# A two-layer vision block on one Trainium2 core: spectral buffers that swap roles, expert work taken batch by batch, contiguous weights, another split of the scattered writes, another order on GpSimd

**Trace summary.** The page is one execution under the profiler, slowest core; times in us unless marked ns, Lnnn a source line. Parts: engine busy times, 40 slices in busy tenths (PEclk is TensorE's granted clock), DMA queues, the critical chain, the costliest instruction groups (busy, mean ns, idle before and its releaser), DMA issues. The chain is left out here.

```text
span 9373.1 us, 126584 instructions
## 1 busy us (share of the span) xinstructions
PE 7630.5 (81%) x30318; PEld 4652.1 (50%) x30318; DVE 6866.7 (73%) x12520; ACT 6034.7 (64%) x10599; POOL 4418.4 (47%) x3798
## 2 busy tenths in 40 slices
PE   6899999999999997988888878988978888882200
PEld 4566666666666665444444367877833333331100
DVE  4788888888888887899999864764678888882100
ACT  3789998999989997888888811111167777771000
POOL 1677777777777773777777720220200000001456
PEclk9999999999999998999999989999999999996555
DMA  4467666666666667666666511011088888886442
GB/s 147 90 117 125 117 125 116 122 116 125 114 121 118 125 117 179 251 253 271 258 267 262 214 59 74 23 52 74 24 247 273 274 278 277 273 279 168 3 2 1
DMA packets 1203190, 1436.73 MB, mean 153 GB/s; under 512 B 260401, under 2 KB 1115185, under 8 KB 1165233
## 3 DMA queue, kind: packets, MB, share of 16 engines
q1 hardware_dynamic: 1081170, 1431.82, 56.7%
q10 hardware_dynamic: 99232, 0.46, 1.4%
q0 software_dynamic: 22528, 1.44, 0.4%
HBM read 692.53 MB, written 740.45 MB: 153 GB/s over the span
## 5 line engine op out<-in xcount | busy, mean ns | idle before, releaser
L418 POOL TENSOR_TENSOR ap_x_low<-ap_x,ap_x_high 128x512 fp32r<-128x512 f32 x512 | 666.0, 1301 | 592.8 <-DVE ap_x_high L85 592.8
L1864 POOL DMA_INDIRECT ea_xg<-s_x3t,ea_rowi x32 | 29.2, 913 | 1819.0 <-DVE ea_em L1810 1807.6
L994 POOL TENSOR_TENSOR rn_xr<-rn_xr,rn_xn 128x512 f32<-128x512 f32 x512 | 649.4, 1272 | 420.0 <-DVE rn_xn L905 420.0
L434 POOL TENSOR_TENSOR ap_x_low<-ap_x,ap_x_high 128x512 fp32r<-128x512 f32 x512 | 769.2, 1503 | 51.6 <-DVE ap_x_high L85 51.6
L1379 PE MATMUL es_pc<-es_x,g_cen 128*128 128x512 f32 x1024 | 586.2, 655 | 200.4 <-DVE es_x L1469 200.1
L93 PE MATMUL ap_pc<-ap_x_low,g_cen_high 128*128 128x512 f32 x1024 | 619.0, 605 | 125.2 <-POOL ap_x_low L434 123.3
L85 DVE CAST ap_x_high<-ap_x 128x512 fp32r<-128x512 f32 x1024 | 629.8, 615 | 68.8 <-DMA ap_x<-in_x 58.7
L412 POOL TENSOR_TENSOR ap_qm_low<-ap_qe,ap_qm_high 128x512 fp32r<-128x512 f32 x512 | 654.2, 1278 | 41.0
L788 PE MATMUL rn_pv<-rn_wy,g_VT 128*128 128x256 f32 x2160 | 550.7, 418 | 132.3 <-DVE rn_xn L905 115.3
L557 DVE SCALAR_TENSOR_TENSOR ap_qe<-ap_qe,ap_qs 128x512 f32<-128x512 f32 x512 | 637.0, 1244 | 4.1 <-ACT ap_qs L521 4.1
L989 POOL TENSOR_TENSOR rn_xr<-rn_xr,rn_wy 128x2048 f32<-128x2048 f32 x128 | 580.6, 4570 | 100.5 <-ACT rn_wy L944 100.5
(11 more groups left out here) (256 smaller groups left out, 22186.4 us busy)
## 6 DMA issues: line engine op xcount, KB each, us to landing
rn_wy<-s_wxs SPq DMA_DIRECT2D x34, 4096.0 KB, 15.9
ap_x<-in_x SPq DMA_DIRECT2D x64, 2048.0 KB, 9.1
s_x1s<-ap_x SPq DMA_DIRECT2D x64, 2048.0 KB, 22.1
s_wxs<-ap_wx SPq DMA_DIRECT2D x64, 2048.0 KB, 17.0
rn_xr<-s_x1s SPq DMA_DIRECT2D x32, 4096.0 KB, 12.2
s_rs<-rn_xr SPq DMA_DIRECT2D x32, 4096.0 KB, 11.5
es_rr<-s_rs SPq DMA_DIRECT2D x64, 2048.0 KB, 22.8
out_dram<-es_x SPq DMA_DIRECT2D x64, 2048.0 KB, 27.5
```

Source lines behind the costliest of these rows:

```text
L418: nc.gpsimd.tensor_tensor(by_windows(x1_low, slot), tile_of(x1, slot), by_windows(x1_high, slot), ALU.subtract).then_inc(low1_ready, 1)
L434: nc.gpsimd.tensor_tensor(x_low[:, slot % 4], x_line(slot), x_high[:, slot % 4], ALU.subtract).then_inc(low_ready, 1)
L994: t(flat(xr, half)[:, c], flat(xr, half)[:, c], xn[:, u % 4], ALU.add).then_inc(r_ready, 1)
```

**Starting point.**

| | before |
|---|---|
| time, median of 3 runs | 9362.83 us (9359.97 to 9370.07) |
| profiled execution: time / span | 9374.82 us / 9373.1 us |
| mean granted TensorE clock | 0.92 |
| busy TensorE (matmul) | 7630.5 us, 81% |
| busy VectorE | 6866.7 us, 73% |
| busy ScalarE | 6034.7 us, 64% |
| busy GpSimd | 4418.4 us, 47% |

**Computes.**

```python
# layer 0: linear attention with per-head sums, then a batch-normed recurrence over time
x = x + linear_attention(ln(x), q_w, kv_w, proj_w)
t = t + scan(sigmoid(bn(ln(t) @ W) + y @ V.T))
# layer 1, first half: 2x2 max+mean pooling to 128x128, spectral gate, bilinear resize
f = rfft2(y, norm='ortho')
o2 = softshrink(mix2(mix1(f) + b1) + b2)        # block-diagonal complex mixes of channels
y = irfft2(o2 * f, norm='ortho') + y
x = x + resize(y, (B, C, H, W), 'bilinear')
# layer 1, second half: each of 64 experts picks its 8 best tokens of every batch
probs = softmax(ln(t) @ gate_w.T + gate_b, axis=1)
vals, idx = top_k(probs.transpose(0, 2, 1), 8)
pooled = sum_k(gathered[b, k, e] * topv[b, k, e])
out = gelu([pooled, 1] @ weight1[e]) ; out = [out, 1] @ weight2[e]
outputs = zeros.at[b, idx].add(out * topv)      # 4 x 64 x 8 = 2048 token columns touched
```

**Patch.**

- `attention_pass`: in GpSimd's part of a step, the subtraction that makes x1_low moves from before the one that makes x_low to after it.
- `spectral`: two large buffers instead of `ya` and `yb`, and they swap roles from batch to batch. The next batch's map is loaded into the buffer of the spectrum once the inverse transform has read it, ahead of this batch's writes on the same queue; the first is loaded at the start. VectorE waits for the written-out map (`out_free`) before the gate's first work tile.
- `experts_apply`: row numbers are made per batch, gathers of a batch start when its row numbers are there, and centring, variance and pooling run batch by batch as a pipeline of VectorE and ScalarE. The weights lie in DRAM so that one DMA of eight experts reads 16 KB per partition in one piece, for both layers (before: 2 KB pieces, one DMA, for layer one; four DMAs of 512-byte pieces for layer two).
- The column writes are divided 94 / 92 / 70 experts among SyncE, ScalarE and GpSimd (before 86 / 86 / 84).

```diff
# attention_pass, gpsimd
-                if at := locate(r, k, 8, TILES):      # x1_low, ahead of x_low
-                    ...
                 if at := locate(r, k, 0, TILES):      # x_low
                     ...
+                if at := locate(r, k, 8, TILES):
+                    turn, slot, t = at
+                    pool.wait_ge(high1_ready, t + 1)
+                    wait(pool, w_ready, t - 3)
+                    nc.gpsimd.tensor_tensor(by_windows(x1_low, slot), tile_of(x1, slot), by_windows(x1_high, slot),
+                                            ALU.subtract).then_inc(low1_ready, 1)
# spectral
-        ya = s.sb("ya", [128, n * n])
-        yb = s.sb("yb", [128, 2 * NK * n])
+        y = [s.sb(f"y{i}", [128, 2 * NK * n]) for i in range(2)]
+        def buffers(par):
+            return y[par], y[1 - par], y[1 - par][:].rearrange("p (c s) -> p c s", s=2 * NK)
 # sync
+            def load(b):
+                sp.dma_start(y[b % 2][:, 0:n * n], d["ys"][:, b:b + 1].rearrange("p o w c -> p (o w c)")).then_inc(y_in, 16)
+            load(0)
             sp.wait_ge(mix_kept, 11)
-            with sp.Fori(0, B) as b:
-                sp.wait_ge(batch_free, b + 1)
-                sp.dma_start(ya[:], d["ys"][:, bass.ds(b, 1)].rearrange("p o w c -> p (o w c)")).then_inc(y_in, 16)
+            for b in range(B):
+                if b + 1 < B:
+                    sp.wait_ge(inv_ready, b * fours + fours)
+                    load(b + 1)
                 for i in range(2, fours + 2):
                     half = i % 2
                     sp.wait_ge(fin_done, b * fours + i - 1)
...
 # vector, ahead of the gate
+                        if j == 0:
+                            dve.wait_ge(out_free, b + 1)
...
-                wait_alone(dve, fin_done, b * fours + fours, batch_free)
# experts_apply
-        SP_TO, POOL_TO = 22, 42
-        SP_FIRST, POOL_FIRST = 8, 26
+        SP_TO, POOL_TO = 30, 36
+        SP_FIRST, POOL_FIRST = 8, 30
...
-                for q in range(HC):
-                    sp.dma_start(wbuf[:, buf].rearrange("p e (q o) -> p e q o", q=HC)[:, :, q],
-                                 d["w2"][first:first + PER, q * 128:(q + 1) * 128].rearrange("e p o -> p e o")
-                                 ).then_inc(w_in[buf], 16)
+                of_layer = d["w1"] if unit < UNITS else d["w2"]
+                sp.dma_start(wbuf[:, buf], of_layer[:, first:first + PER]).then_inc(w_in[buf], 16)
...
 # vector, in the merge of batch b (before: once for all batches, after the merges)
+                chain(v.tensor_scalar(rowi[:, b], tok[:, b], float(b * TOK), None, ALU.add))
+                ... # five more on rowp, rowj, rowi of this batch
+            def center(b):
+                dve.wait_ge(got[b], 16 * TOPK)
+                chain(v.tensor_reduce(mean[:, of(b)], xg[:, of(b)], AX.X, ALU.add))
+                chain(v.tensor_scalar(mean[:, of(b)], mean[:, of(b)], 1.0 / C, None, ALU.mult))
+                v.tensor_tensor(xh[:, of(b)], xg[:, of(b)], over_c(mean[:, of(b)]), ALU.subtract).then_inc(centered, 1)
+            for r in range(B + 2):
+                if r < B:
+                    center(r)
+                if 1 <= r <= B:
+                    variances(r - 1)
+                if r >= 2:
+                    m = pool_tokens(r - 2)
 # gpsimd
-            pool.wait_ge(merged, MERGES)
             for b in range(B):
+                pool.wait_ge(merged, 1 + (b + 1) * PER_BATCH)
                 for k in range(TOPK):
                     pool.indirect_dma_start(...).then_inc(got[b], 16)
```

More of the change, by code:

```diff
@@ L413, in step @@
                                             ).then_inc(mapped_low, 1)
-                if at := locate(r, k, 8, TILES):
[L415 to L419, removed]
                 at = locate(r, k, 4, TILES)
@@ L1035, in spectral @@
         y_out = s.sems("y_out0 y_out1")
-        edge_out, passed, batch_free = s.sems("edge_out passed batch_free")
+        edge_out, passed, out_free = s.sems("edge_out passed out_free")
         block = s.block()
@@ L1039, in spectral @@
                                       ((0, 1), (1, 3), (3, 5), (1, 2), (3, 4), (5, 6), (6, 7)))
-        z = yb[:].rearrange("p (c s) -> p c s", s=2 * NK)
+        def buffers(par):
+            return y[par], y[1 - par], y[1 - par][:].rearrange("p (c s) -> p c s", s=2 * NK)
         def line(buf, i):
@@ L1085, in _ @@
                         wait_alone(sp, edge_out, b * 32 + 32, passed)
-                for half in range(2):
-                    wait_alone(sp, y_out[half], b * (8 * fours) + 8 * fours, passed)
+                wait_alone(sp, y_out[0], b * (8 * fours) + 8 * fours, passed)
+                wait_alone(sp, y_out[1], b * (8 * fours) + 8 * fours, out_free)
         @block.tensor
@@ L1100, in _ @@
             pe.wait_ge(mix_kept, 11)
[L1102 to L1136, removed]
-                        if i >= 2:
[L1138 to L1173, removed]
@@ L1175, in evacuate @@
-        def evacuate(eng, copy, e, b):
+            with pe.Fori(0, B // 2) as turn:
+                for par in range(2):
+                    b = turn * 2 + par
+                    ya, yb, z = buffers(par)
+                    pe.wait_ge(y_in, b * 16 + 16)
+                    for i in range(fours):
+                        if i >= 4:
+                            pe.wait_ge(t_kept[i % 2], b * (fours // 2) + i // 2 - 1)
+                        for h in range(4):
+                            m = nc.tensor.transpose(pb[i % 4][:, h * n:(h + 1) * n], ya[:, 4 * i + h:n * n:n], g["iden"][:])
+                        m.then_inc(t_ready, 1)
+                    for e in range(2):
+                        pe.wait_ge(t_kept[e], b * (fours // 2) + fours // 2)
+                    for i in range(fours):
+                        if i >= 4:
+                            pe.wait_ge(rows_kept[i % 2], b * (fours // 2) + i // 2 - 1)
+                        for c in range(4):
+                            m = mm(pb[4 + i % 4][:, c * n:(c + 1) * n], line(yb, 4 * i + c), RW, start=True, stop=True)
+                        m.then_inc(rows_ready, 1)
+                    for e in range(2):
+                        pe.wait_ge(rows_kept[e], b * (fours // 2) + fours // 2)
+                    for j in range(fpairs + 1):
+                        if j < fpairs:
+                            if j >= 2:
+                                pe.wait_ge(f_kept, b * fpairs + j - 1)
+                            for u, freq in enumerate(range(2 * j, min(2 * j + 2, NK))):
+                                o = pb[j % 2][:, u * 2 * n:(u + 1) * 2 * n]
+                                both = 0 < freq < last
+                                m = mm(o, line(q, re_slot(freq)), CS, start=True, stop=not both)
+                                if both:
+                                    m = mm(o, line(q, im_slot(freq)), SC, start=False, stop=True)
+                            m.then_inc(f_ready, 1)
+                        if j:
+                            i = j - 1
+                            pe.wait_ge(f_kept, b * fpairs + i + 1)
+                            if i >= 2:
+                                pe.wait_ge(prod_ready, b * fpairs + i - 1)
+                            live = min(2, NK - 2 * i)
+                            for u in range(2 * live):
+                                nc.tensor.transpose(pb[2 + i % 2][:, u * n:(u + 1) * n], f[:, i % 2, u * n:(u + 1) * n], g["iden"][:])
+                            for u in range(live):
+                                o = pb[4 + i % 2][:, u * 2 * n:(u + 1) * 2 * n]
+                                mm(o, f[:, i % 2, 2 * u * n:(2 * u + 1) * n], mixm[:, 0:2 * n], start=True, stop=False)
+                                m = mm(o, f[:, i % 2, (2 * u + 1) * n:(2 * u + 2) * n], mixm[:, 2 * n:4 * n],
+                                       start=False, stop=True)
+                            m.then_inc(mixed, 1)
+                    pe.wait_ge(z_ready, b * fpairs + fpairs)
+                    for i in range(fours):
+                        if i >= 2:
+                            for e in range(2):
+                                pe.wait_ge(inv_kept[e], b * fours + i - 1)
+                        for c in range(4):
+                            ch = 4 * i + c
+                            mm(pb[i % 2][:, c * n:(c + 1) * n], z[:, ch, 0:n], C_, start=True, stop=True)
+                        for c in range(4):
+                            ch = 4 * i + c
+                            m = mm(pb[2 + i % 2][:, c * n:(c + 1) * n], z[:, ch, 2:n + 2], S_,
+                                   start=True, stop=True)
+                        m.then_inc(inv_ready, 1)
+                    for e in range(2):
+                        pe.wait_ge(inv_kept[e], b * fours + fours)
+                    for i in range(fours):
+                        if i >= 2:
+                            pe.wait_ge(fin_kept, b * fours + i - 1)
+                        for h in range(4):
```

(164 more changed lines are left out.)

60 lines of the change are left out of this document (8 added, 52 removed).

**Outcome.** The edit saved 1.7% of the run time.

| | before | after |
|---|---|---|
| time, median | 9366.45 us (4 runs, 9359.97 to 9370.83) | 9212.06 us (4 runs, 9200.84 to 9217.23) |
| ratio after / before | | 0.9833, 95% interval 0.9821 to 0.9845 |
| profiled execution: span | 9373.1 us | 9215.4 us |
| mean granted TensorE clock | 0.92 | 0.927 |
| busy TensorE (matmul) | 7630.5 us | 7621.6 us |

A forecast was written before the change was run, and what follows sets the result against it. The prediction took the stages to run one after another, so gains add: attention pass 90, spectral stage 50, experts' stage 48, column writes 80, together 268 us, so 9095 us; range 9030 to 9170 us.

The forecast's parts named there:

- the wait for x_low in the attention pass: Attention pass: with x_low made ahead of x1_low, 90 us of TensorE's 123 us wait over 512 tiles go.
- The column writes: End of kernel: GpSimd issues last; fourteen experts fewer for it, six more for ScalarE, save 80 us.
- The spectral stage: Spectral stage: three map loads behind the final transform give 83 us, less 10 to 15 per batch; net 50 us.
- Gathers, pooling and weights: Experts' stage: earlier gathers with overlapping pooling save about 33 us, contiguous weights in one issue about 15; together 48 us.
- The way to the slower side: Attention pass: TensorE waits for x1_low 0.6 us more in each of 512 steps, 300 us, giving 9400 us; slower: chance 0.02.

**Why the prediction was right in its direction and too large.**

**The main cause of the measured gain: less work for the queue that ends last (GpSimd's column writes), and less standing still ahead of it.** The kernel went from 9366.45 to 9212.06 us. The largest part is the split of the 2048 column writes: with the old split put back alone, the changed kernel took 9278.3 us, 66 us more. By landmarks of the two traces, 61 us of the 158 lie in that stage, 52 us in gathering, pooling and the experts' weights, 34 us in the spectral stage, and 14 us in the attention pass; the remaining stages differ by 4 us the other way, which is scatter (the resize and scan stage alone took from 1657 to 1666 us in the traces of the changed kernel and its variants).

**The step that failed: the wait for x_low in the attention pass (90 us forecast, 14 us measured).** The prediction read TensorE's 123 us of waiting for x_low as a small wait in each of 512 tiles, caused by x1_low standing ahead of it on GpSimd. The list of waits has the count: 36 waits, one of 12 us and 31 of 3.1 to 3.5 us, one between each turn of 16 tiles and the next. Their cause is a third piece of GpSimd's program that stood in the code between the two, the copy and split of the key-value sums. It waits for TensorE's last matmul with the old sums, and x_low comes only behind it. In one place of the trace after: 997.29 us last matmul, 997.89 copy, 999.62 x_low, 1001.12 TensorE goes on after 3.44 us. The change didn't touch that order, and the waits stayed at 118 us. With this copy moved to the end of the step, and nothing else, the kernel took 9080.15 us, 132 us less than the changed kernel, and the waits for x_low fell from 118.1 us to the 11.8 us of the start. The pass ended 125 us earlier: TensorE was idle for 80 us less, and its same 11906 matmuls were busy for 45 us less, since the granted clock no longer fell to its lower level (1.2 GHz) at the pauses. With the turned order undone and nothing else, the kernel took 9213.98 us, the same as with it within the scatter of the runs. This step alone makes 76 of the 110 us between forecast and measured gain in the two traces.

**VectorE and GpSimd were busy for less, and that bought at most 15 us of the pass.** The turned order moved GpSimd's subtraction away from VectorE's clipping of the mapped queries (scalar_tensor_tensor, 128x512). One of these took 1244 ns on average before, 702 ns after, and 1193 ns with the old order put back alone. That is 277 us of the 406 us by which VectorE's busy time fell over the kernel; 126 us more lie in its rounding casts (615 and 492 ns each). In its place stands a longer wait for ScalarE, 607 us and not 224, as VectorE didn't bound the pass; TensorE did, busy for 101.6 of 105 us of a turn in the kernel before. The rows before and after:

```profile
L557 DVE SCALAR_TENSOR_TENSOR ap_qe<-ap_qe,ap_qs 128x512 f32<-128x512 f32 x512 | 637.0, 1244 | 4.1 <-ACT ap_qs L521 4.1
...
L557 DVE SCALAR_TENSOR_TENSOR ap_qe<-ap_qe,ap_qs 128x512 f32<-128x512 f32 x512 | 359.6, 702 | 4.3 <-ACT ap_qs L521 4.3
```

The Trainium skill, page "SBUF — State Buffer", section "🔬 SBUF: two separate sides", says that a VectorE instruction with two SBUF inputs and a GpSimd instruction that reads SBUF take a shared port pair in turn, each for its whole instruction. The trace agrees: in the kernel before, 255 of the 512 took over 900 ns, all of them started while GpSimd made x1_low, and each ended about 549 ns after that subtraction (of 1.5 us) did. In the kernel after 16 did so.

**The column writes: right mechanism, mis-sized (80 us forecast, 61 us measured).** The prediction took 6.8 us per expert for GpSimd, the mean of its last 217 us, which for 14 experts gives 93 us less, and took 13 us off for contention without a row for them. In the last 131 us (9237 to 9368) both other queues were silent, and GpSimd needed 6.3 us per expert. While all three issue, it needs 8.2 (577 us for 70 experts in the kernel after), and with the new split it works beside the others nearly to the end. So it gave up cheap experts and kept dear ones: 638 us of writes before and 577 after. The rates of SyncE and ScalarE stayed: ScalarE took 526 us for 86 experts before and 567 us for 92 after, 6.1 and 6.2 us each.

**The spectral stage: right in kind, wrong in the reason for the loss, mis-sized (50 us forecast, 34 us measured).** The wait ahead of turning the map cost TensorE 20.1 us and not 110.8, as forecast. In return the final transform stands still, which was forecast at 10 to 15 us a batch (the net of 50 us is the upper end of that sum: 83 us less 30 to 45); TensorE's wait there rose from 12.1 to 65.8 us, 18 us for each of three batches. The stated reason was that load and writes share a queue. Issued on ScalarE's queue instead, the load left the time at 9209.34 us and the wait for the first write at 19.6 us (20.0 on one queue), so the shared queue isn't the cause. The Trainium skill, page "DMA: Bandwidth & Descriptors", section "🎯 Rules for kernel authors", says that transfers from several engines run on the same 16 DMA engines and interleave. The trace agrees with both: on two queues, 80 packets of the load and 80 of the write ran between 5686 and 5698 us. But the load's were 64 KB and 2.4 us each, the write's 2 KB, so the first 260 KB write landed after 20.9 us, while the 8 MB took 24.6. With the load in sixteen pieces between the writes the kernel took 9186.91 us, 25 us less; how much of the rest is the DMA engines' bandwidth wasn't measured.

**Gathers, pooling and weights: right (48 us forecast, 52 us measured).** From the first merge to the first transpose of pooled tokens passed 96.7 us before and 64.9 after. The first gather started 25.0 us behind the first merge before and 8.1 after, so 17 us come from starting earlier and 15 from gathering and pooling batch by batch. From there to the copied outputs passed 92.4 and 72.0 us. No run took one of these parts back alone, so their causes are read from the two traces. Which part of the second is contiguous reads and which the single issue was not separated.

**The way to the slower side didn't come.** TensorE was to wait for x1_low in every step; it has no such wait. GpSimd waited for VectorE's rounding ahead of x1_low in 467 of 512 tiles (390.7 us), and by then x_low was done.

**What to carry to other kernels.**

Before a wait is divided by the number of tiles, look at how often it occurs and how long the longest is: 36 waits in 512 tiles point to what happens once per turn, not to the order within a tile. Then follow the awaited instruction back on its own engine, through everything that stands ahead of it in program order, the rare pieces too; a rare piece that waits for the end of the other engine's step must stand behind all that the next step needs first. When work moves from one queue to another, size it by the rate that the queue has while the others are busy.

**What the runs showed of the hardware that I had not expected.**

- A write of 260 KB issued 3.9 us behind a load of 8 MB, on another queue, landed after 20.9 us; the median of all such writes in that kernel is 2.1 us. The DMA engines gave the two queues turns by packets and not by bytes (80 and 80 between 5686 and 5698 us), and the load's packets were 64 KB where the write's were 2 KB. Another issuing engine was no way past the large transfer; cutting the load into pieces with 4 KB packets was, in part (25 us).
- After a pause of 3.44 us TensorE's granted clock read 0.62 on average in the next 3.7 us in the kernel before (part of it at 1.2 GHz, the rest at 2.4), and the longest matmuls took 1061 ns and not 592. At the like place of the kernel after it read 1.00: not every pause lowers it. In the attention pass of either kernel, from 260 us on, the clock stood at 1.2 GHz for 95 us; with the pauses gone it never did, and the same matmuls took 45 us less.
- GpSimd's single-column writes took 8.2 us per expert beside two other issuing queues and 6.3 us alone (167 writes in 131.0 us at the end of the kernel before), with the same median of 537 ns per DMA instruction; the difference lies between the instructions.
